# Cross attention's output projection: inside the head-pair loop in place of a stage behind it

## The edit

The stage behind the loop is gone for the cross attention (it stays for the linear attention). In each turn `ao` is split straight from PSUM, the pair's two slices of Wo are loaded and split, and 24 matmuls run in the next turn, between that turn's scores and the next query projection, into banks 2, 3, 6 and 7. VectorE adds the four banks to `x` in each turn. The last pair's 24 matmuls come after the loop. `aoT` is no longer used by the cross attention. The first weights, biases and broadcast rows of the linear attention get memory of their own and are all loaded just before the loop's loads.

```diff
@@ SyncE
             for j in range(JB):
                 rk_load(0, j)
+            wo_r = Wo.rearrange("(h k p) n -> h k p n", k=2, p=P)
+            for k in range(2):
+                e.dma_start(wo_raw[:, k, :], wo_r[0, k]).then_inc(wo_in[k], 16)
+            for n in range(4):
+                e.dma_start(lw_raw[n][:, :, :], lw_r[n][0]).then_inc(lw_in[n], 16)
+            e.dma_start(kq_b[:, 0, :], ..., allow_slow_non_contiguous=True).then_inc(lin_in, 16)
+            e.dma_start(kq_b[:, 1, :], ..., allow_slow_non_contiguous=True).then_inc(lin_in, 16)
+            e.dma_start(bb_B[:, :], ...)
+            e.dma_start(bw_raw[:, :, :], ...)
+            e.dma_start(v_bias[:, :], ....to_broadcast([P, INNER])).then_inc(lin_in, 16)
+            e.dma_start(ob_B[:, :], ....to_broadcast([P, D])).then_inc(lin_in, 16)
             with e.Fori(1, HP) as p:
                 e.wait_ge(wq_ready, p)
                 e.dma_start(wq_raw[:, :, :], ...).then_inc(wq_in, 16)
...
                 for j in range(JB):
                     e.wait_ge(s_ready, p * 4 + (j - 3))
                     rk_load(p, j)
-            wo_load(e, 0, Wo, [lambda: lw_load(0), lambda: lw_load(1), lin_small, ...])
+                for k in range(2):
+                    e.wait_ge(wo_ready, p * 2 + (k - 1))
+                    e.dma_start(wo_raw[:, k:k + 1, :], ...).then_inc(wo_in[k], 16)
@@ the new functions
+        YB = (2, 3, 6, 7)
+        def xo_act_weights(e, i):
+            if not isinstance(i, int) or i > 0:
+                e.wait_ge(y_ps, i * TT)
+            for k in range(2):
+                e.wait_ge(wo_in[k], i * 16 + 16)
+                e.activation(wo_h[:, k, :], wo_raw[:, k, :], ACT.Copy).then_inc(wo_hi_s, 1)
+        def xo_pool_weights(e, i):
+            for k in range(2):
+                e.wait_ge(wo_hi_s, i * 2 + (k + 1))
+                e.tensor_tensor(wo_l[:, k, :], wo_raw[:, k, :], wo_h[:, k, :], ALU.subtract).then_inc(wo_ready, 1)
+        def xo_act_heads(e, i):
+            for k in range(2):
+                e.wait_ge(ao_ps, i * 2 + (k + 1))
+                e.activation(ao_h[:, k, :], ps[:, 6 + k, :], ACT.Copy).then_inc(ao_hi_s, 1)
+        def xo_dve_heads(e, i):
+            for k in range(2):
+                e.wait_ge(ao_hi_s, i * 2 + (k + 1))
+                e.tensor_tensor(ao_l[:, k, :], ps[:, 6 + k, :], ao_h[:, k, :], ALU.subtract).then_inc(ao_split, 1)
+        def xo_pe(e, i):
+            e.wait_ge(wo_ready, i * 2 + 2)
+            e.wait_ge(ao_split, i * 2 + 2)
+            for t in range(TT):
+                tk = slice(t * P, (t + 1) * P)
+                for k in range(2):
+                    m = mm3(ps[:, YB[t], :], ao_h[:, k, tk], ao_l[:, k, tk], wo_h[:, k, :], wo_l[:, k, :], k == 0, k == 1)
+                m.then_inc(y_ps, 1)
+        def xo_dve(e, i):
+            for t in range(TT):
+                e.wait_ge(y_ps, i * TT + (t + 1))
+                e.tensor_tensor(x[:, t, :], x[:, t, :], ps[:, YB[t], :], ALU.add).then_inc(x_ready, 1)
@@ ScalarE, in pair(i, more)
                     xa_act_q(e, i + 1, 0)
                     xa_act_q(e, i + 1, 1)
+                xo_act_weights(e, i)
                 xa_act_pT(e, i, 0)
...
                     xa_act_qp(e, i + 1)
+                xo_act_heads(e, i)
-            wo_act(e, 0)
@@ VectorE, in pair(i, more, y)
                 xa_dve_norm(e, i, 3)
+                if y is not None:
+                    xo_dve(e, y)
                 if more:
                     xa_dve_qsplit(e, i + 1, 0)
...
-                xa_dve_ao(e, i)
+                xo_dve_heads(e, i)
...
-            wo_dve(e, 0)
+            xo_dve(e, HP - 1)
-            add_y(0)
@@ TensorE, in pair(i, more, y)
                     xa_pe_scores(e, i, j)
+                if y is not None:
+                    xo_pe(e, y)
                 if more:
                     xa_pe_q(e, i + 1, 0)
                     xa_pe_q(e, i + 1, 1)
-                else:
-                    wo_pe_first(e, 0)
...
-            with e.Fori(0, HP - 1) as i:
-                pair(i, True)
-            pair(HP - 1, False)
-            wo_pe(e, 0)
+            pair(0, True)
+            with e.Fori(1, HP - 1) as i:
+                pair(i, True, i - 1)
+            pair(HP - 1, False, HP - 2)
+            xo_pe(e, HP - 1)
```

More of the change, by code:

```diff
@@ L94, in perceiver_block @@
         attn = ExitStack()
-        aoT = sbuf(attn, "aoT", [P, H, T])
         wo_raw = sbuf(attn, "wo_raw", [P, 2, D])
@@ L100, in perceiver_block @@
         ao_l = sbuf(attn, "ao_l", [P, 2, T], F32R)
+        lw_raw = [sbuf(attn, f"lw_raw{n}", [P, DC, 2 * P]) for n in range(4)]
+        v_bias = sbuf(attn, "v_bias", [P, INNER])
+        ob_B = sbuf(attn, "ob_B", [P, D])
+        kq_b = sbuf(attn, "kq_b", [P, 2, H])
+        bw_raw = sbuf(attn, "bw_raw", [P, DC, H])
+        bb_B = sbuf(attn, "bb_B", [P, H])
         xat = ExitStack()
@@ L108, in perceiver_block @@
         u_l = sbuf(xat, "u_l", [P, CC, B, 2, SQ], F32R)
+        wv_h = sbuf(xat, "wv_h", [P, CC, 2 * P], F32R)
+        wv_l = sbuf(xat, "wv_l", [P, CC, 2 * P], F32R)
         ctxT = sbuf(xat, "ctxT", [P, CC, NKV])
@@ L119, in perceiver_block @@
         wv_raw = sbuf(xat, "wv_raw", [P, CC, 2 * P])
-        wv_h = sbuf(xat, "wv_h", [P, CC, 2 * P], F32R)
-        wv_l = sbuf(xat, "wv_l", [P, CC, 2 * P], F32R)
         sq = sbuf(xat, "sq", [P, B, 2, SQ])
@@ L136, in perceiver_block @@
         lin = ExitStack()
+        aoT = sbuf(lin, "aoT", [P, H, T])
         xn_b = sbuf(lin, "xn_b", [P, TT, D])
-        lw_raw = [sbuf(lin, f"lw_raw{n}", [P, DC, 2 * P]) for n in range(4)]
         lw_h = [sbuf(lin, f"lw_h{n}", [P, DC, 2 * P], F32R) for n in range(4)]
@@ L149, in perceiver_block @@
         ones_r = sbuf(lin, "ones_r", [P, P], F32R)
-        kq_b = sbuf(lin, "kq_b", [P, 2, H])
         vt = sbuf(lin, "vt", [P, TT, 2 * P])
-        v_bias = sbuf(lin, "v_bias", [P, INNER])
         at = sbuf(lin, "at", [P, 2, T])
@@ L155, in perceiver_block @@
         mask = sbuf(lin, "mask", [P, P])
-        ob_B = sbuf(lin, "ob_B", [P, D])
-        bw_raw = sbuf(lin, "bw_raw", [P, DC, H])
         bw_h = sbuf(lin, "bw_h", [P, DC, H], F32R)
         bw_l = sbuf(lin, "bw_l", [P, DC, H], F32R)
-        bb_B = sbuf(lin, "bb_B", [P, H])
         betaT = sbuf(lin, "betaT", [H, T])
@@ L225, in perceiver_block @@
         lst = sbuf(moe, "lst", [1, 4, ML + 1], I32)
+        y_back = sbuf(moe, "y_back", [P, 2, TT, D])
         w13_raw = sbuf(moe, "w13_raw", [P, 2, DC, 2 * FF])
@@ L229, in perceiver_block @@
         w2_raw = sbuf(moe, "w2_raw", [P, 2, FC, D])
-        y_back = sbuf(moe, "y_back", [P, 2, TT, D])
         moe.close()
@@ L264, in perceiver_block @@
         pT_ps, pT_ready, u_ps, u_hi_s, u_ready = sem("pT_ps"), sem("pT_ready"), sem("u_ps"), sem("u_hi_s"), sem("u_ready")
-        ao_ps, ao_ready = sem("ao_ps"), sem("ao_ready")
+        ao_ps, ao_ready, ao_hi_s = sem("ao_ps"), sem("ao_ready"), sem("ao_hi_s")
         wo_in = [sem("wo_in0"), sem("wo_in1")]
@@ L360, in layernorm_split_dve, with spans, wo_load @@
                                 xT_hi[:, :, tk], ALU.subtract).then_inc(xT_ready, 1)
-        def spans(n):
-            return ((1, HP, None),) if n == 0 else ((1, 4, 0), (4, 5, 1), (5, 6, 2), (6, 7, 3), (7, HP, None))
-        def wo_load(e, n, W, loads):
+        X1, X2 = TT * HP, TT * HP + TT
+        YB = (2, 3, 6, 7)
[29 more added lines that the diff above has]
+                e.tensor_tensor(x[:, t, :], x[:, t, :], ps[:, YB[t], :], ALU.add).then_inc(x_ready, 1)
+        def spans():
+            return ((1, 4, 0), (4, 5, 1), (5, 6, 2), (6, 7, 3), (7, HP, None))
+        def wo_load(e, W, loads):
             Wr = W.rearrange("(h p) n -> h p n", p=P)
             for k in range(2):
-                if n:
-                    e.wait_ge(wo_ready, H * n + k - 1)
+                e.wait_ge(wo_ready, H + k - 1)
                 e.dma_start(wo_raw[:, k, :], Wr[k]).then_inc(wo_in[k], 16)
@@ L376, in wo_load @@
                 for k in range(2):
-                    e.wait_ge(wo_ready, i * 2 + (H * n + k - 1))
+                    e.wait_ge(wo_ready, i * 2 + (H + k - 1))
                     e.dma_start(wo_raw[:, k, :], Wr[i * 2 + k]).then_inc(wo_in[k], 16)
-                e.wait_ge(ao_ready, H * (n + 1))
+                e.wait_ge(ao_ready, H * 2)
                 loads[i - 1]()
@@ L382, in wo_load, with wo_act_head @@
                 for k in range(2):
-                    e.wait_ge(wo_ready, i * 2 + (H * n + k - 1))
+                    e.wait_ge(wo_ready, i * 2 + (H + k - 1))
                     e.dma_start(wo_raw[:, k:k + 1, :], Wr[bass.ds(i * 2 + k, 1)].rearrange("h p n -> p h n"))\
                         .then_inc(wo_in[k], 16)
[L387 to L391, removed]
+        def wo_act_head(e, i, k):
+            e.wait_ge(wo_in[k], i * 16 + (HP + 1) * 16)
+            e.wait_ge(ao_ready, i * 2 + (H + k + 1))
+            e.wait_ge(wo_mm, i * 2 + (H + k - 1))
```

(141 more changed lines are left out.)

## The computation

```python
def xattn(hidden, ctx):                    # 16 heads of width 128
    q = rmsnorm((hidden @ Wq).heads(), gq)
    k = rmsnorm((ctx @ Wk).heads(), gk)
    v = (ctx @ Wv).heads()
    p = softmax(q @ k.T / sqrt(128))
    return (p @ v).reshape(T, 2048) @ Wo   # Wo: 2048 x 512
x = x + xattn(layernorm(x), ctx)
x = x + linear_attention(layernorm(x))     # chunked, 16 heads, gated, projected by o_w
x = x + moe(layernorm(x))                  # top 6 of 32 experts, and a shared one
```

## The kernel as it stood

| what | value |
|---|---|
| time, median of 3 runs (lowest to highest) | 1164.84 us (1163.49 to 1167.41) |
| the profiled execution's own time | 1160.29 us |
| its span | 1158.3 us |
| PE busy in the span | 1027.4 us, 89% |
| DVE, ACT, POOL busy | 651.0, 540.5, 274.0 us |
| DMA moved | 151.46 MB, mean 131 GB/s |

### Its profile

One profiled execution on the slowest core, in us unless ns is written; L12 is line 12 of the kernel. 1 busy time (PEld: TensorE's weight loads), 2 busy tenths in 40 slices (PEclk: granted clock), 3 DMA queues, 4 the chain that ended last, 5 costly groups with the idle time before them and its releaser, 6 DMA issues.

```text
span 1158.3 us, 17870 instructions
## 1 busy us (share of the span) xinstructions
PE 1027.4 (89%) x5300; PEld 845.6 (73%) x5301; DVE 651.0 (56%) x947; ACT 540.5 (47%) x888; POOL 274.0 (24%) x188
## 2 busy tenths in 40 slices
PE   6999799999998978889888899889889897999892
PEld 5787588889886657778777787668667676667661
DVE  5554355555553566755557655556457565656564
ACT  5444566666653444454333533432245454454451
POOL 2100111111112423332123402500123232333221
PEclk9899999999999988999888999989999899999997
DMA  8000622222203422211122006102378999998996
GB/s 290 1 1 21 200 65 73 73 72 78 78 25 84 145 72 73 72 54 54 36 72 91 0 18 207 55 37 76 87 226 242 320 254 305 318 321 241 325 306 162
DMA packets 107145, 151.46 MB, mean 131 GB/s; under 512 B 11888, under 2 KB 73584, under 8 KB 106992
## 3 DMA queue, kind: packets, MB, share of 16 engines
q1 hardware_dynamic: 98816, 131.48, 36.0%
q0 software_dynamic: 8304, 19.67, 7.8%
HBM read 150.99 MB, written 14.55 MB: 143 GB/s over the span
## 4 chain that ended last, share of the span: by engine, by line
PE 54%; issue 13%; DVE 12%; DMA 11%; ACT 4%; SPq 3%; POOL 3%; POOLq 0%; DVEq 0%; ACTq 0%
PE ps L303 11%; PE ps L304 10%; PE ps L305 10%; DMA w_raw<-in_w 8%; PE ps L814 7%; PE ps L614 4%; PE ps L589 4%; DVE q_r L727 3%; POOL wo_l L402 2%; PE ps L691 2%; DVE kq L730 1%; DVE w_l L826 1%; PE ps L568 1%; ACT w_h L821 1%; DVE v_scale L747 1%
## 5 line engine op out<-in xcount | busy, mean ns | idle before, releaser
L826 DVE TENSOR_TENSOR w_l<-w_raw,w_h 128x1408 fp32r<-128x1408 f32 x78 | 126.6, 1639 | 66.1 <-ACT w_h L821 66.1
L821 ACT ACTIVATE w_h<-w_raw 128x1408 fp32r<-128x1408 f32 x78 | 106.0, 1374 | 94.7 <-DMA w_raw<-in_w 88.3
L814 PE MATMUL ps<-w_raw,hT 128*128 (+3 forms) x264 | 121.9, 598 | 7.1 <-DMA w_raw<-in_w 6.2
L636 POOL TENSOR_TENSOR lw_l<-lw_raw,lw_h 128x1024 fp32r<-128x1024 f32 x32 | 78.8, 2471 | 182.1 <-ACT lw_h L632 182.1
L303 PE MATMUL ps<-w_h,xeT_h 128*128 x288 | 101.1, 351 | 22.3 <-DVE w_l L826 22.0
L914 POOL DMA_INDIRECT xe<-xn_scratch,take x39 | 38.5, 987 | 276.6 <-DVE ob L887 193.9
L304 PE MATMUL ps<-w_l,xeT_h 128*128 x288 | 95.6, 332 | 0.0
L305 PE MATMUL ps<-w_h,xeT_l 128*128 x288 | 95.3, 331 | 0.0
L814 PEld LDWEIGHTS ps<-w_raw,hT 128*128 128x128 f32 (+1 forms) x264 | 48.0, 190 | 51.5 <-issue 50.6
L303 PEld LDWEIGHTS ps<-w_h,xeT_h 128*128 128x128 f32 x288 | 56.4, 196 | 31.6 <-issue 31.3
L303 PE MATMUL ps<-xT_hi,lw_h 128*128 128x512 f32 x192 | 77.6, 404 | 0.0
(11 more groups left out here) (285 smaller groups left out, 2531.1 us busy)
## 6 DMA issues: line engine op xcount, KB each, us to landing
w_raw<-in_w SPq DMA_DIRECT2D x82, 704.0 KB
w_raw<-in_w SPq DMA_DIRECT2D x40, 512.0 KB
rkB<-rk_scratch SPq DMA_DIRECT2D x64, 128.0 KB, 3.2
w_raw<-in_w SPq DMA_DIRECT2D x40, 192.0 KB
wq_raw<-in_Wq SPq DMA_DIRECT2D x8, 512.0 KB, 5.0
wo_raw<-in_Wo SPq DMA_DIRECT2D x16, 256.0 KB, 2.7
lw_raw<-in_kwT SPq DMA_DIRECT2D x8, 512.0 KB, 3.4
lw_raw<-in_qwT SPq DMA_DIRECT2D x8, 512.0 KB, 3.4
```

The costliest lines, as they stand in the source:

```text
L636: e.tensor_tensor(lw_l[n][:, :, :], lw_raw[n][:, :, :], lw_h[n][:, :, :], ALU.subtract).then_inc(lw_ready[n], 1)
L814: m = e.matmul(ps[:, 6 + k, :], hT[r, k, c, :], part_of(w2_raw, w, r, c, every), start=c == 0, stop=c == FC - 1)
L821: e.activation(w13_h[:, k, :, f], w13_raw[:, k, :, f], ACT.Copy).then_inc(w13_hi_s, 1)
L826: e.tensor_tensor(w13_l[:, k, :, f], w13_raw[:, k, :, f], w13_h[:, k, :, f], ALU.subtract).then_inc(w13_ready, 1)
```

## On the chip

The kernel now needs 0.77% more time.

The changed kernel takes 1174.43 us (median of 20 runs, 1166.83 to 1179.8) against 1165.14 us of the kernel before in runs beside it. The ratio is 1.0077, with a 95% interval from 1.0057 to 1.0097: it is slower, by about 9 us. The profiled execution of the changed kernel took 1169.12 us, with a span of 1167.4 us; the span before was 1158.3 us.

What follows compares the result with a forecast made beforehand. The prediction took TensorE to bound the loop, busy for all 28.70 us of a turn. A loss of 15 us at the loop's start minus a gain of 5 made 10 us slower: 1175 us, range 1164 to 1187.

Steps and rivals of the forecast that it cites:

- The separate stage is loose and gives back 40.5 us: Stage behind the loop, 48.5 us from a head's last copy to the last residual add: about 8 us stay, 40.5 saved.
- TensorE is the bound in the loop: In the loop, TensorE has no gap: 24 matmuls lengthen six turns by 5.7 us each, 34 in all; splits about 1.
- The adds to the residual hide on VectorE under the query projection: In the loop's turns, VectorE's adds were to hide under the query projection, with no time counted for them.
- The loads ahead of the second pair's query weights delay them by about 14 us: At the loop's start, twelve loads in a full queue: 3.8 MB take 10 to 14 us, word lists perhaps 2 more.
- TensorE restarts slower after its idle time, about 1 us: At the loop's start, after the wait for the loads, TensorE restarts slower, costing about 1 us.
- Everything waits, since ScalarE does these weights ahead of the first softmax: In the first turn, ScalarE does the second pair's query weights before the first softmax, so everything waits about 14 us.
- The other side: At the loop's start, early loads overlap or issue fast, first turn waits under 2 us longer: about 1161 us; chance faster 0.13.

## Review

### Why the prediction was right

The kernel became 0.77% slower (interval 0.57 to 0.97%), 1174.43 us against 1165.14, because the change issues ten loads of the next part of the model, the linear attention, ahead of the load on which the first turn of the loop over head pairs waits, the second pair's query weights. These ten loads alone delay that turn by 14.1 us, more than the move of the projection gains. With them two places later in the queue, behind the second pair's query and key weights, and the same bytes loaded, the kernel took 1159.92 us, 0.36% less than before (interval 0.04 to 0.68%); issued behind the loop, 1158.76 us. The prediction was 1175 us with a range of 1164 to 1187, made of a loss at the loop's start and a smaller gain in the projection. Its main steps held, and some of its terms were off.

- *The separate stage is loose and gives back 40.5 us.* Held. From the last head's leaving PSUM to the last add to the residual it was 48.51 us before and 7.91 us after, 40.6 us less. Before, TensorE had 168 matmuls there; at the pace of the 24 that remain (5.72 us) they would take 40.0 us. TensorE was busy with them for 43.25 us, at a granted clock of 0.96 in place of 1.00, and idle for 5.26 us, of which 4.2 us were five waits for VectorE's split of a head. The longest of them stands behind ScalarE's wait for a slice of Wo, as two rows of the kernel before show:

```profile
363.50 0.63 ACT L392 ACTIVATE wo_h<-wo_raw 128x512 fp32r<-128x512 f32 x1 [7.89 <-DMA wo_raw<-in_Wo]
...
366.61 0.50 PE L303 MATMUL ps<-wo_h,ao_h 128*128 128x512 f32 x1 [2.05 <-DVE ao_l L397]
```

  Now the one remaining pair's 24 matmuls run without a wait between them.
- *TensorE is the bound in the loop, so the same 24 matmuls lengthen six turns by 5.7 us each and ScalarE's splits by 0.2 more.* Held. A turn went from 28.70 us to 34.55, with TensorE busy for 34.43 of it; over the six turns it is 33.93 us more, against about 35 forecast.
- *The adds to the residual hide on VectorE under the query projection.* This step holds in six turns and fails in the last. The last turn has no next query projection, and the transposes that write the same PSUM banks wait for the adds. The timeline of VectorE and TensorE in the changed kernel's last turn shows this:

```profile
392.34 2.47 DVE L404 TENSOR_TENSOR x<-x,ps 128x512 f32<-128x512 f32 x4
...
394.27 1.25 PE L640 MATMUL ps<-ident,sc 128*128 128x128 f32 x8 [1.43 <-DVE x L404]
```

  The last turn is 2.24 us longer (24.53 against 22.29), and this wait is 1.43 us of it; the cause of the other 0.8 us stays open. The prediction counted the last turn as unchanged.
- *The loads ahead of the second pair's query weights delay them by about 14 us.* Held in sum: 15.43 us in the two traces. One of its parts was off. The prediction gave 10 to 14 us to 3.8 MB and perhaps 2 us to the two lists of single words. With the lists alone moved behind the second pair's query and key weights, the first weight split came 4.43 us sooner, more than twice that estimate; the eight other loads cost 9.7 us and the two slices of Wo about 1.3 us, together within the 10 to 14 us.
- *TensorE restarts slower after its idle time, about 1 us.* This step fails. The restart is there (the granted clock was 0.50 for 2.7 us), but it lies off the path, and the rest of the first turn was 0.82 us shorter than before (31.98 against 32.80); the last section shows the rows.
- *Everything waits, since ScalarE does these weights ahead of the first softmax.* Held: with the ten loads behind the second pair's query and key weights both the weight split and the last add came 14.1 us sooner, so no part of the delay was made up on the way.
- *The other side: the early loads overlap, and the loop's gain remains, 1161 us.* This is not what the change does, but it is what the same code does with the loads elsewhere: 1159.92 and 1158.76 us. The projection's move is thus a gain of about 4 to 6 us, 4.4 and 5.6 in these two kernels, that the place of the loads hid.

In the two traces these terms (15.43 and 33.93 and 2.24 us more, 40.6 and 0.82 us less) sum to a loss of 10.2 us at the last add to the residual. That the forecast came so close is in part luck: the delay at the start was 1.4 us and the last turn 2.2 us above their terms, the six turns 1.1 us and the rest of the first turn 1.8 us below, and these misses nearly cancel. Past the last add the changed trace is 1.3 us shorter, which no run here explains; the spread of single executions is larger than that.

### What to carry to other kernels

When a stage that hid loads goes away, its loads need a new place, and the earliest one is not the safest: look for the first load in the same queue that an engine already waits for, and put the others behind it. Price such a load by how it is cut and not by its bytes alone, since here 16 KB of single words cost 4.4 us, nearly half of the 9.7 us that 3.3 MB cost. Matmuls moved from a stage with waits into a loop that TensorE fills cost their full time there, so the gain is only what the old stage lost beyond them in waits and in slower matmuls, less what the loop waits anew, here about 5 of 48 us.

### What the runs showed of the hardware

A slow restart of TensorE's clock can be free. The timeline of TensorE in the changed kernel, from the end of its long idle time in the first turn (some rows of the query projection, and what follows it):

```profile
148.71 0.80 PE L303 MATMUL ps<-xT_hi,wq_h 128*128 128x512 f32 x1 [17.45 <-POOL wq_l L545]
...
151.43 0.63 PE L303 MATMUL ps<-xT_hi,wq_h 128*128 128x512 f32 x1
...
154.25 0.40 PE L303 MATMUL ps<-xT_hi,wq_h 128*128 128x512 f32 x1
...
157.22 2.03 PE L605 MATMUL ps<-ones,sq 128*128 128x128 f32 x16
159.29 2.05 PE L653 MATMUL ps<-pT,ctx 128*128 128x128 f32 x16
```

And in the kernel before, where TensorE had been idle for only 2.08 us:

```profile
133.09 0.50 PE L303 MATMUL ps<-xT_hi,wq_h 128*128 128x512 f32 x1 [2.08 <-POOL wq_l L505]
...
141.58 2.94 PE L568 MATMUL ps<-ones,sq 128*128 128x128 f32 x16 [1.86 <-ACT sq L475]
144.31 2.73 PE L614 MATMUL ps<-pT,ctx 128*128 128x128 f32 x16
```

After 17.45 us of idle time the granted clock from 148.71 to 151.40 was 0.50, the lower level of 1.2 GHz, and the query projection took 7.6 us (148.71 to 156.34) in place of 5.6. Its result is read only when ScalarE is through with its exponentials, 10.3 us after its first weight split in both kernels (155.50 after 145.18, 139.90 after 129.56), so the slow stretch lay beside the path. Before, the projection ran at full clock and TensorE then waited 1.86 us for ScalarE; from 141.58 to 144.20 the mean granted clock was 0.68, and the sums of squares and the context rows took 2.94 and 2.73 us, where after they took 2.03 and 2.05. These lay on the path: ScalarE, which has no idle time there after the change, was idle for 2.26 us until they were done:

```profile
147.08 0.60 ACT L500 ACTIVATE u_h<-ps 128x512 fp32r<-128x512 f32 x1 [2.26 <-PE ps L614]
```

In the changed kernel and in the three with its loads moved the projection took 7.0 to 7.6 us, and the rest of the first turn 31.97 to 32.00 us, whether TensorE was idle for 3.2 us ahead of it or for 17.

A load was not taken up sooner for being needed. The Trainium skill, "DMA: Bandwidth & Descriptors", section "Two DMAs through the same engine are not ordered", states that within one queue of one DMA engine descriptors start in order. The runs agree with that: the query weights landed 5.7 us after their issue with nothing new ahead of them, and, counted from the first of the eight loads that open the loop (`rkB`), 14.1 us later with the ten loads ahead of them than with the same ten behind.

Most of this delay shows already at the issue. SyncE issued the query weights 23.08 us after that first load with the ten ahead and 9.48 us with the ten behind; issuing the second list of single words alone took it 5.75 us, where a load of 512 KB beside it took 0.4 to 0.8. But the issue is not all of it: with only the two lists moved back the query weights were issued 6.3 us sooner than in the changed kernel, and landed only 4.4 us sooner. Whether the delay would be as long with the ten loads issued by another engine, no run here shows.
